# Mixing batches with 64-row by 64-column products in two row halves of the array

### Which function is being tuned?

```python
att   = softmax(mlp(cond), axis=-1)                       # (64, 8)
agg_w = einsum('bk,koi->boi', att, weight[..., 0])        # a 32 x 32 mixer for each batch
agg_b = att @ bias_k
y     = einsum('boi,bih->boh', agg_w, x) + agg_b[:, :, None]
# layer 0: x = x + y @ W_org.T + lora(y), with expert coefficients from y.mean(axis=1)
# layer 1: x = x + unpermute(down(gelu(up(permute(conv(x) + ctx + bias)))))
```

### What was edited?

Each mix product is cut into two halves of 64 rows (two batches), with the 64 mixer columns of the same two batches. Rows 0 to 63 write `ps_a[0]`, rows 64 to 127 write `ps_a[1]`, so each bank now has a half of both groups. VectorE copies the two mixers of a chunk into `mix_now` ahead of the mix, and adds the bias in two instructions for each group.

```diff
+        mix_now = sb("mix_now", [P, NG, P])
...
             def y_add(i, g):
-                ve.wait_ge(s_mix, NG * i + g + 1)
-                bias = mix_bias[:, bass.ds(i * TN + P * g, P)].unsqueeze(1).broadcast_to([P, PH, P])
-                ve.tensor_tensor(yf[:, g, :].rearrange("p (r t) -> p r t", r=PH),
-                                 ps_a[g][:, :].rearrange("p (r t) -> p r t", r=PH), bias,
-                                 ALU.add).then_inc(s_yf, 1)
+                ve.wait_ge(s_mix, NG * (i + 1))
+                for h in range(2):
+                    bias = mix_bias[:, bass.ds(i * TN + P * g + R * h, R)].unsqueeze(1).broadcast_to([P, PH, R])
+                    ve.tensor_tensor(yf[:, g, :].rearrange("p (r h t) -> p h r t", r=PH, h=2)[:, h],
+                                     ps_a[h][:, PH * R * g:PH * R * g + PH * R].rearrange("p (r t) -> p r t", r=PH),
+                                     bias, ALU.add).then_inc(s_yf, 1)
...
+            def next_mixers(i):
+                ve.wait_ge(s_mix, NG * i)
+                ve.tensor_copy(mix_now[:, :, :], mixer[:, bass.ds(i * NG, NG), :]).then_inc(s_mk, 1)
...
                 z_bias(i - 1)
+                if more:
+                    next_mixers(i + 1)
...
-            ve.tensor_tensor(mixer[:, 0:NG, :].rearrange("p g (q o) -> p g q o", q=BG),
+            ve.tensor_tensor(mix_now[:, :, :].rearrange("p g (q o) -> p g q o", q=BG),
...
             permutation_copied()
+            ve.wait_ge(s_mx[0], 16 * BG)
+            next_mixers(1)
...
+            ve.wait_ge(s_mx[1], 16 * BG)
...
             def mix(i, g):
-                pe.wait_ge(s_x[g], 16 * (i + 1))
-                before(pe, s_hf, NL * i)
+                landed, multiplied = value(16 * (i + 1), filled), value(NL * i, taken)
+                turn = value(i + 1, mixed)
+                pe.wait_ge(s_bp, 1)
+                pe.wait_ge(s_mk, turn)
+                pe.wait_ge(s_x[g], landed)
+                before(pe, s_hf, multiplied)
                 for r in range(PH):
-                    last = mm(ps_a[g][:, P * r:P * r + P], xs[:, g, P * r:P * r + P],
-                              mixer[:, i * NG + g, :], start=True, stop=True)
+                    for h in range(2):
+                        rows = slice(R * h, R * h + R)
+                        at = PH * R * g + R * r
+                        last = mm(ps_a[h][:, at:at + R], xs[rows, g, P * r:P * r + P],
+                                  mix_now[rows, g, rows], start=True, stop=True)
                 last.then_inc(s_mix, 1)
...
-            pe.wait_ge(s_mx[0], 16 * BG)
             for g in range(NG):
                 mix(1, g)
...
-            pe.wait_ge(s_mx[1], 16 * BG)
```

More of the change, by code:

```diff
@@ L441, in y_high @@
                     before(sc, s_yu, i)
-                sc.wait_ge(s_yf, NG * i + g + 1)
+                sc.wait_ge(s_yf, 2 * (NG * i + g + 1))
                 sc.copy(y_h[:, :, P * g:P * g + P],
@@ L588, in y_add @@
             def y_add(i, g):
-                ve.wait_ge(s_mix, NG * i + g + 1)
-                bias = mix_bias[:, bass.ds(i * TN + P * g, P)].unsqueeze(1).broadcast_to([P, PH, P])
-                ve.tensor_tensor(yf[:, g, :].rearrange("p (r t) -> p r t", r=PH),
-                                 ps_a[g][:, :].rearrange("p (r t) -> p r t", r=PH), bias,
-                                 ALU.add).then_inc(s_yf, 1)
+                ve.wait_ge(s_mix, NG * (i + 1))
[4 more added lines that the diff above has]
+                                     bias, ALU.add).then_inc(s_yf, 1)
             def y_sum(i, g):
-                ve.wait_ge(s_yf, NG * i + g + 1)
+                ve.wait_ge(s_yf, 2 * (NG * i + g + 1))
                 ve.tensor_reduce(ysum[:, :, BG * g:BG * g + BG],
@@ L860, in _ @@
             taken, filled = pe.alloc_register("taken"), pe.alloc_register("filled")
+            mixed = pe.alloc_register("mixed")
             def value(v, register):
@@ L943, in lora_down @@
                     pe.wait_ge(s_yl, NG * (i + 1))
-                    pe.wait_ge(s_yf, NG * (i + 1))
+                    pe.wait_ge(s_yf, 2 * NG * (i + 1))
                 elif there(i - 1):
```

### What does the profiler show before the change?

How to read it: one execution, slowest core, us unless ns; L and a number is a source line. 1 busy time by engine, 2 the same in 40 slices (tenths; PEclk the granted TensorE clock), 3 DMA queues, 4 the chain that set the end, 5 groups by cost and what they waited for, 6 DMA issues and landing times.

```text
span 270.1 us, 5528 instructions
## 1 busy us (share of the span) xinstructions
PE 258.3 (96%) x2073; PEld 198.4 (73%) x2073; DVE 110.8 (41%) x228; ACT 114.7 (42%) x203; POOL 76.2 (28%) x69
## 2 busy tenths in 40 slices
PE   5999999999999999999999999999999999999873
PEld 4779887687767877586858776887668785856862
DVE  7383885436334532335330633163325423113442
ACT  5271503131754086325723483428531863135440
POOL 4000000005040454046131804082405531365400
PEclk9986999999999999999999999999999999999999
DMA  2954553235162545266434545264526522564502
GB/s 50 290 213 181 154 147 69 87 123 151 34 120 81 157 82 126 29 186 122 122 39 155 136 63 112 82 190 60 117 59 188 80 45 36 178 123 73 58 16 64
DMA packets 31968, 29.70 MB, mean 110 GB/s; under 512 B 5322, under 2 KB 27210, under 8 KB 31954
## 3 DMA queue, kind: packets, MB, share of 16 engines
q1 hardware_dynamic: 26578, 22.16, 27.5%
q0 software_dynamic: 5376, 7.34, 17.4%
HBM read 13.50 MB, written 11.80 MB: 94 GB/s over the span
## 4 chain that ended last, share of the span: by engine, by line
PE 82%; issue 9%; DMA 3%; DVE 3%; ACT 1%; POOL 0%; POOLq 0%; DVEq 0%
PE ps_b L936 9%; PE ps_b L938 8%; PE ps_b L937 8%; PE ps_a L936 7%; PE ps_a L937 6%; PE ps_a L938 6%; PE ps_up L910 6%; PE ps_up L958 5%; PE ps_a L879 5%; PE ps_dn L976 4%; DMA gat<-ztab,index 2%; PE ps_up L931 2%; PE ps_up L919 2%; PE ps_b L872 1%; PE ps_a L1033 1%
## 5 line engine op out<-in xcount | busy, mean ns | idle before, releaser
L371 POOL DMA_INDIRECT gat<-ztab,index x28 | 27.4, 980 | 110.2 <-issue 64.4
L380 POOL DMA_INDIRECT out_t<-oT,isc x28 | 44.5, 1588 | 40.5 <-ACT oT L479 34.1
L936 PE MATMUL ps_a<-y_h,dw_h 128*128 128x256 f32 x128 | 38.5, 301 | 0.8 <-DVE hf L642 0.8
L937 PE MATMUL ps_a<-y_l,dw_h 128*128 128x256 f32 x128 | 36.7, 287 | 0.0
L938 PE MATMUL ps_a<-y_h,dw_l 128*128 128x256 f32 x128 | 36.6, 286 | 0.0
L473 ACT ACTIVATE act<-ps_up 128x512 f32<-128x512 f32 x56 | 29.0, 604 | 10.5 <-PE ps_up L958 10.4
L656 DVE TENSOR_TENSOR x<-ps_b,xr 128x512 f32<-128x512 f32 x14 | 9.7, 692 | 52.9 <-PE ps_b L938 52.9
L443 ACT CAST y_h<-yf 128x512 fp32r<-128x512 f32 x16 | 9.8, 619 | 46.6 <-DVE yf L591 24.9
L936 PEld LDWEIGHTS ps_a<-y_h,dw_h 128*128 128x128 f32 x128 | 25.0, 195 | 3.3 <-issue 2.0
L642 DVE TENSOR_TENSOR hf<-ps_a,coefT 128x512 f32<-128x512 f32 x16 | 11.0, 691 | 37.6 <-PE ps_a L938 37.5
L937 PEld LDWEIGHTS ps_a<-y_l,dw_h 128*128 128x128 f32 x128 | 25.1, 196 | 0.0
(11 more groups left out here) (194 smaller groups left out, 417.7 us busy)
## 6 DMA issues: line engine op xcount, KB each, us to landing
xs<-in_x SPq DMA_DIRECT2D x16, 256.0 KB, 2.8
x1p<-x SPq DMA_DIRECT2D x64, 64.0 KB, 2.2
ztab<-z SPq DMA_DIRECT2D x7, 512.0 KB, 2.6
out_t<-x1T SPq DMA_DIRECT2D x14, 256.0 KB, 2.7
stage_w<-in_down SPq DMA_DIRECT2D x2, 512.0 KB, 6.3
stage_w<-in_Wt SPq DMA_DIRECT2D x2, 512.0 KB, 8.2
act<-in_up SPq DMA_DIRECT2D x2, 512.0 KB, 8.5
mix_bias<-kern_b_tab SPq DMA_DIRECT2D x1, 768.0 KB, 6.3
```

The source lines that it names most:

```text
L371: pool.indirect_dma_start(out=gat[:, t, :], out_offset=None, in_=ztab[odd], in_offset=bass.IndirectOffsetOnAxis(ap=ig[:, t:t + 1], axis=0) ...
L380: pool.indirect_dma_start(out=out.rearrange("l (c t) -> (l c) t", t=TN), out_offset=bass.IndirectOffsetOnAxis(ap=isc[:, t:t + 1], axis=0), ...
L936: mm(dst, lh, rh, start=start, stop=False)
L937: mm(dst, lh, rl, start=False, stop=False)
```

### What were the times without the change?

| | before |
|---|---|
| time, median of 3 runs | 274.18 us (271.83 to 274.87) |
| the profiled execution | 271.94 us, span 270.1 us |
| TensorE (PE) busy | 258.3 us, 96% of the span |
| VectorE (DVE) busy | 110.8 us, 41% |
| ScalarE (ACT) busy | 114.7 us, 42% |
| share of TensorE in the chain that ended last | 82% |
| mix products (L879), TensorE busy | 17.2 us, 128 records |
| mix products, weight loads busy | 17.0 us, 128 records |

### What was predicted before the run?

The prediction took TensorE, busy 96% of the span, to bound the steady chunks; halved streaming gains nothing, split and waits add 0.7 us, the start 1.8 us, together +2.5 on 274.18; forecast 276.4 us, range 272.8 to 279.0.

### Did it help?

Run time went up by 2.3%.

| | before | after |
|---|---|---|
| time, median | 273.97 us (4 runs, 271.83 to 274.87) | 279.38 us (4 runs, 278.81 to 279.48) |
| the profiled execution, span | 270.1 us | 276.9 us |

The ratio is 1.0233, with a 95% interval of 1.0182 to 1.0284: the change makes the kernel slower.

A forecast was written before the change was run, and what follows sets the result against it.

The forecast's parts named there:

- Its own sum, 274.18 + 2.5: Whole kernel: all terms together add 2.5 us to a time before of 274.18 us; the forecast given was 276.4 us.
- A pair of half-height products costs what one whole product did: Steady chunks' mix: 32 half-height records make 16 pairs of 0.111 us, again 1.78 us, so halved streaming buys nothing.
- The argument for it from a 64-column load: Near the start: L1168's one-row, 64-column loads take 0.115 us, L1176's 128x128 loads 0.226 us, so loads go by columns.
- Changing the array's split, with two further waits, adds about 0.1 us a chunk, 0.7 us in all: Steady chunks on TensorE: split changes and two waits add about 0.1 us a chunk, 0.7 us over seven.
- The second mix waits for a copy that VectorE makes too late, and then for VectorE's sums, 1.8 us: Start: copy follows permutation copies ending at 36.44 us; x1 sum starts near 41.8 instead of 40.08; about 1.8 us lost.
- The pace at the start was taken as half, and as the same in both kernels: Near the start: everything was said to run at half pace; no term was given for a changed pace.
- The way to the other side: Eight mixes: half-height loads take half the time or hide, giving about 269.5 us; chance of over 1% faster 0.12.

### Why was the prediction wrong?

The change makes the kernel 2.3% slower (279.38 against 273.97 us). The main cause is the row halves: each mix changes the array's split and back for 0.38 us, 2.7 us over seven chunks, and gains nothing in between, since a product's cost is its weight load. Next comes a wait for a copy, 1.7 us, and last, with some 1 us of the medians, a later start of TensorE's full pace. The forecast was 276.4 us, with the right direction and too small a size: it put the change of the split at a quarter of its cost, and the later full pace at nothing. (Its own sum, 274.18 + 2.5, is 276.7 us; the 0.3 us between are not accounted for.)

- **A pair of half-height products costs what one whole product did.** Right. With products of full height and 64 moving columns the 32 records of a mix took 3.52 us, 0.110 us each, no less than with 128 moving columns (0.111). The load of 128 stationary columns sets the time. In halves the same number of records takes 1.93 us, of which 0.15 us is going in: two row groups do run side by side, their loads starting 7 ns apart and the next pair 112 ns later.
- **The argument for it from a 64-column load was unsound.** The prediction set two records of 0.115 us with 64 loaded columns beside eight of 0.226 us with 128, "at half pace". TensorE was at full pace from 14.84 to about 17.9 us, where the first stood, and at half pace (granted 0.50) behind 20 us, where the second stood. At half pace, in the kernel after, the short ones took 0.35 us for two, 0.176 each, which is less than 0.226 but more than half of it. The step's conclusion held; this row did not carry it.
- **Changing the array's split, with two further waits, adds about 0.1 us a chunk, 0.7 us in all.** This is the step that failed. The term was mis-sized, and no row stood behind it: it is 0.38 us (a chunk went from 28.77 to 29.15 us), and for seven mixes 2.7 us. The mix took 1.93 instead of 1.78 us, and the product behind it 0.43 instead of 0.23 us. With whole products, the copied tile and the further waits, a chunk was 28.77 us again, so the waits cost nothing; with the mix parted into two stretches it was 29.56 us. The rows to read it from stood in the trace before: in the same chain, the first product behind the 32-row products of another step (L958) took 0.43 us where its neighbours took 0.24.
- **The second mix waits for a copy that VectorE makes too late, and then for VectorE's sums, 1.8 us.** Right in the wait. TensorE stood still for 1.42 us. With the copy put ahead of the instructions in which VectorE makes the low parts of the up weights, that was gone, the coefficients' product came 1.62 us earlier, and the time fell from 279.38 to 277.62 us. With the copy kept and the halves undone, the cost was 1.67 us. The last 0.3 us of the 1.8 came out by luck: the forecast had VectorE's sums end last, but VectorE's next step, the sum that writes x1, waited for TensorE's products (with the halves undone VectorE was idle for 0.86 us ahead of it), and what was added was a second mix of 2.02 instead of 1.78 us.
- **The pace at the start was taken as half, and as the same in both kernels.** This term was missing, the second step that failed. The profile before had TensorE at full pace from 14.84 us; after, it came at 28.9 us, and 3.12 us were lost up to the end of the work ahead of the second mix. With the first mix alone put back to whole products, full pace was there at 15 us again. The kernel before has that early pace in some executions only (nine of 20 by their mean granted clock, with a span 3.0 us shorter). Over all variants it came in 17 of 39 executions with whole products in the first mix and in none of ten with short ones. So the term is worth 3.1 us in the profile, and about 1 us in the medians, which is what the other two terms leave of 5.4 us.

The sum, for executions without the early pace: 273.1 us of before, plus 2.6 for the row halves, plus 1.8 for the copy, makes 277.5 us. The changed kernel's profiled execution has 276.9 us and the three others 277.5, so the sum is good to some 0.6 us, and its meeting the 277.5 is partly luck: their mean granted clock (0.991 or 0.992 against 0.996) leaves room for another 2 to 3 us at half pace, by an estimate from these means, which the sum has not. The two terms are the differences of medians of the runs with one part each: 275.7 us with halves and an early copy, 274.9 us with whole products and the late copy. The medians are of few runs, so each term is good to some tenths: from the executions with the early pace the copy comes out at 2.3 us.

The way to the other side, a pair at 0.055 us and 7 us gained, did not happen: half-height loads ran side by side but were no shorter.

What stays open is what sets the early pace in one execution and not in the next, and why short products keep it away. The traces show what went ahead of it (a mix of whole or of short products), and which kind an unprofiled execution was is inferred from its mean granted clock.

### What carries over to other kernels?

Ask first which half of a product sets its time. Where a record takes as long with 8 or 64 moving columns as with 128, the weight load does, and cutting the product into row halves with fewer moving columns only doubles the loads that then have to be hidden. Count the changes of the array's split and price them by the first product behind each (here 0.35 to 0.4 us for going in and out), and lay split stretches together. And a copy that feeds TensorE belongs in its engine's order where the data is there, not where it is convenient: placed a few instructions earlier, it held TensorE up no more.

### What did the runs show of the hardware?

- Ahead of the first recorded change of the clock the profile reads a granted 1.00, whatever the pace: in the kernel after, from 11.3 to 28.9 us, TensorE ran at half pace under a reading of 1.00. Eight records with 128x128 loads (L1195) took 1.81 us there, as the same eight did before at a granted 0.50.
- Two 64-row weight loads in different row groups run side by side (7 ns apart, pairs 112 ns apart) and are no shorter than a 128-row load (205 against 209 ns on average). Entering the split took 0.15 us, and the first product behind it 0.20 us more.
- Early full pace was followed by a fall: where it came at 15 us (four profiled executions), the granted clock was 0.50 for some 7 us from about 18 us on; still the span was 3.0 us shorter in the kernel before.
- A standstill of TensorE of 1.42 or 1.43 us ahead of the second mix stood in five profiled executions. In three the granted clock then fell to 0.50 for 3 to 7 us (first mix alone in whole products; full height; mixes apart), in two it did not (the changed kernel; whole products). In the three without the standstill it did not fall there.
